# Decoder kernel: padding rows written earlier, the expert slots written out, the first loads in another order

**Trace summary.** One profiled execution on the slowest core, in us unless ns is written; L12 is line 12 of the kernel. 1 busy time (PEld: TensorE's weight loads), 2 busy tenths in 40 slices (PEclk: granted clock), 3 DMA queues, 4 the chain that ended last, 5 costly groups with the idle time before them and its releaser, 6 DMA issues.

```text
span 1327.3 us, 21298 instructions
## 1 busy us (share of the span) xinstructions
PE 1165.7 (88%) x7328; PEld 838.6 (63%) x7329; DVE 610.6 (46%) x2173; ACT 513.1 (39%) x1300; POOL 198.7 (15%) x264
## 2 busy tenths in 40 slices
PE   6989999999999999784499999994788999999985
PEld 4867777777777777453255555552555777667764
DVE  2254646465555555543111111112657666675621
ACT  3354545353535454321122222221255555455431
POOL 0101111212121121211200000002322212221000
PEclk9999999999999999876699999997689999999998
DMA  6101001020202010002111111112112123301222
GB/s 203 55 18 61 25 29 64 25 72 25 72 25 72 20 69 17 9 17 72 55 44 43 40 40 40 40 43 60 40 37 96 34 88 104 112 32 66 77 76 83
DMA packets 37400, 72.93 MB, mean 55 GB/s; under 512 B 6978, under 2 KB 22210, under 8 KB 35010
## 3 DMA queue, kind: packets, MB, share of 16 engines
q1 hardware_dynamic: 33858, 62.34, 14.0%
q0 software_dynamic: 3456, 9.44, 2.2%
HBM read 57.08 MB, written 14.68 MB: 54 GB/s over the span
## 4 chain that ended last, share of the span: by engine, by line
PE 71%; DVE 10%; issue 9%; ACT 6%; POOL 2%; DMA 1%; SPq 1%; DVEq 0%; POOLq 0%; ACTq 0%
PE bank L965 64%; PE bank L990 2%; ACT s_probs L726 2%; PE bank L1039 2%; DVE s_nmax L1627 2%; PE bank L1264 1%; PE bank L1058 1%; DVE s_x L1469 1%; DVE s_w L1801 1%; PE bank L1243 1%; ACT s_probsT L790 1%; PE bank L1093 1%; DVE s_n L1534 1%; DVE s_r L1615 1%; POOL s_w L683 1%
## 5 line engine op out<-in xcount | busy, mean ns | idle before, releaser
L965 PE MATMUL bank<-s_w,s_tT 128*128 x320 | 149.7, 611 | 13.3 <-issue 12.3
L886 ACT ACTIVATE s_w<-bank,s_mcol 128x256 f32<-128x256 f32 x256 | 97.1, 489 | 51.0 <-PE bank L965 50.6
L965 PEld LDWEIGHTS bank<-s_w,s_tT 128*128 128x128 f32 x320 | 58.2, 192 | 81.0 <-issue 80.8
L1801 DVE CUSTOM_DVE_ANT_0 s_w<-bank,s_ki 128x256 f32<-128x256 f32 x256 | 90.6, 419 | 18.0 <-PE bank L965 17.9
L726 ACT ACTIVATE s_probs<-bank,s_nmax 128x256 f32<-128x256 f32 x128 | 59.7, 475 | 83.8 <-DVE s_nmax L1627 83.8
L965 PE MATMUL bank<-s_xT,s_wq 128*128 128x256 f32 x320 | 80.2, 392 | 7.5 <-ACT s_V L736 3.3
L965 PEld LDWEIGHTS bank<-s_xT,s_wq 128*128 128x128 f32 x320 | 60.1, 196 | 19.1 <-ACT s_xT L744 4.1
L965 PE MATMUL bank<-s_probsT,s_V 128*128 128x256 f32 x256 | 68.1, 389 | 3.6 <-ACT s_probsT L790 2.9
L1627 DVE TENSOR_REDUCE s_nmax<-bank 128x2 f32<-128x512 f32 x64 | 44.0, 687 | 54.6 <-PE bank L965 54.0
L965 PE MATMUL bank<-s_KT,s_QT 128*128 128x256 f32 x256 | 66.6, 384 | 1.1 <-ACT s_probs L726 1.1
L1745 DVE TENSOR_TENSOR s_KTo<-bank,s_QTe 128x512 f32<-128x512 f32 x20 | 13.8, 692 | 112.7 <-ACT s_QTe L854 112.7
(11 more groups left out here) (289 smaller groups left out, 2365.6 us busy)
## 6 DMA issues: line engine op xcount, KB each, us to landing
s_w<-in_w SPq DMA_DIRECT2D x24, 512.0 KB, 5.6
s_w<-in_W SPq DMA_DIRECT2D x8, 1024.0 KB, 5.7
s_x<-rows_by_expert SPq DMA_DIRECT2D x40, 128.0 KB, 2.0
expert_out<-s_nT SPq DMA_DIRECT2D x40, 128.0 KB, 1.7
s_cT<-in_cT SPq DMA_DIRECT2D x16, 256.0 KB, 2.9
s_QT<-in_W SPq DMA_DIRECT2D x4, 1024.0 KB, 4.8
s_OT<-in_W SPq DMA_DIRECT2D x4, 1024.0 KB, 6.6
s_xT<-in_xT SPq DMA_DIRECT2D x8, 256.0 KB, 2.7
```

The lines of the kernel that those rows point to most:

```text
L886: ins = a.activation(ring1[4 * (Q % 2) + g][:, t, :], hs_ps[g][:, t, :], ACT.Exp, bias=mcol[:, c, t:t + 1])
L965: return pe.matmul(o, l, rh, start=(k == 0), stop=(k == n - 1))
L1801: ins = v.tensor_tensor_reduce(junk[g][:, t, :], hs_ps[g][:, t, :], mask1[:], -1.0, BIG, ALU.add, ALU.min, nmp[Q % 2][:, t, 32 * g + spare ...
```

**Old kernel.**

| what | value |
|---|---|
| median time of 3 runs | 1330.26 us |
| the profiled execution, its time and its span | 1329.09 us, 1327.3 us |
| TensorE matmul busy over the span | 1165.7 us (88%) |
| 620 to 640 us (routing of the last element, plan, zero rows) | TensorE busy 2.97 us, clock granted 0.50 |
| 675 to 895 us (slots in the loop) | TensorE busy 207.54 of 220 us, clock granted 1.00 |
| 560 to 600 us (body 8 among it) | TensorE busy 31.57 of 40 us, DMA engines busy 4% |
| routing of element 6 done (`posu` written in body 8), routing of element 7 done (body 9) | 573.46 us, 626.45 us |
| time of the chain that ended last, by engine | PE 71%, DVE 10%, issue 9%, ACT 6% |

**Reference program.**

```python
def _moe(x, gate_w, w1, w2, w3):          # x: 8*256 tokens, E = 8 experts, hidden width 512
    xf = x.reshape(-1, H)
    rw, sel = jax.lax.top_k(xf @ gate_w.T, 2)
    rw = jax.nn.softmax(rw)
    out = jnp.zeros_like(xf)
    for e in range(E):
        we = jnp.sum(jnp.where(sel == e, rw, 0.0), axis=-1)
        h = jax.nn.silu(xf @ w1[e].T) * (xf @ w3[e].T)
        out = out + h @ w2[e].T * we[:, None]
    return out
...
x = _layernorm(x + _L0_attn_ref(...)); x = _layernorm(x + _L0_xattn_ref(...))
x = _layernorm(x + _L0_ffn_ref(...))      # attention, then x + _moe(_rmsnorm(x))
x = _layernorm(x + _L1_attn_ref(...)); x = _layernorm(x + _L1_xattn_ref(...)); x = _layernorm(x + _L1_ffn_ref(...))
```

**Modification.** Four parts. (1) VectorE computes in body 8, after the routing of element 6, the row behind each expert's last row so far (`zrow`). In the same body GpSimd zeroes a part of `QT`, and SyncE writes 384 zero rows (256 + 128) for each expert from there, with eight plain DMAs of 384 KB; the scatter of element 7 waits for them. GpSimd's eight indirect writes behind the plan, and three of the plan's 14 steps, are gone. (2) There are 39 slots instead of 40, all written out; loops and the values of their counters are gone. (3) TensorE reads the expert number of slot s+1 once, before the transposes of slot s, and keeps it in a register for `slot_up` and `slot_down`; before, each of the two read it on the spot. (4) At the start xT, wk0 and wv0 are loaded first and wq0 behind them in four parts with a semaphore each; ScalarE's wait for constants moves from before the first copies to their first use. The second layer's weights are loaded in body 8 instead of after body 9.

```diff
-SLOTS = 2 * TOK // P + E
+SLOTS = (2 * TOK - E) // P + E
+NEW = S + P
...
-        zero = cW[:, 0, :]
+        zero = QT[:, 0:NEW // P, :]
...
         @block.sync
         def _(sp):
-            for t, name in ((wq0, "wq0"), (wk0, "wk0"), (wv0, "wv0")):
-                sp.dma_start(t[:], A[name]).then_inc(w0_in, 16)
             sp.dma_start(xT[:], A["xT"][0]).then_inc(xT_in, 16)
+            sp.dma_start(wk0[:], A["wk0"]).then_inc(w0_in, 16)
+            sp.dma_start(wv0[:], A["wv0"]).then_inc(w0_in, 16)
+            for k in range(0, H0 * P, 2 * P):
+                sp.dma_start(wq0[:, :, k:k + 2 * P], A["wq0"][:, :, k:k + 2 * P]).then_inc(wq_in[k // (2 * P)], 16)
...
+                if b == B:
+
+                    FA.full(sp, B - 1, XSC)
+                    for t, name in ((wq1, "wq1"), (wk1, "wk1"), (wv1, "wv1"), (wo1, "wo1")):
+                        sp.dma_start(t, A[name]).then_inc(wC_in, 16)
...
+                if b == B:
+
+                    sp.wait_ge(zeroed, 1)
+                    sp.wait_ge(zrow_ok, 2)
+                    for e in range(E):
+                        row = sp.value_load(zrow[0:1, e:e + 1], min_val=0, max_val=E * REG - NEW)
+                        sp.dma_start(rows_d[bass.ds(row, NEW)].rearrange("(k p) n -> p k n", p=P), zero).then_inc(padded, 16)
...
-            sp.wait_ge(plan, 14)
-            sp.wait_ge(padded, 16 * E)
+            sp.wait_ge(plan, 11)
             sp.wait_ge(scattered, 64 * B)
...
-                apart(sp)
-                row = sp.value_load(slot_r[0:1, bass.ds(s, 1)], min_val=0, max_val=E * REG - P)
+                row = sp.value_load(slot_r[0:1, s:s + 1], min_val=0, max_val=E * REG - P)
                 sp.dma_start(xg[p], rows_d[bass.ds(row, P)]).then_inc(xg_in[p], 16)
...
+                if b == B:
+
+                    FA.full(g, B - 1, XSC)
+                    g.memset(zero, 0.0).then_inc(zeroed, 1)
                 if has(b - 2):
 
+                    if b - 2 == B - 1:
+                        g.wait_ge(padded, 16 * E)
                     g.wait_ge(pos_ok, b - 1)
...
-            g.memset(zero, 0.0).then_inc(zeroed, 1)
-            g.wait_ge(zeroed, 1)
-            g.wait_ge(plan, 14)
-            for e in range(E):
-                g.indirect_dma_start(rows_d, bass.IndirectOffsetOnAxis(ap=padu[:, e:e + 1], axis=0),
-                                     zero, None).then_inc(padded, 16)
...
-            a.wait_ge(consts, 16)
-            a.wait_ge(l1_const, 4)
             for i in (P0, P1, P2, P3, P4):
                 copy_p(0, i)
...
-            pe.wait_ge(w0_in, 16 * 3)
-            for i in (P0, P1, P2, P3, P4):
+            for k, i in enumerate((P0, P1, P2, P3, P4)):
+                if i == P0:
+                    pe.wait_ge(w0_in, 16 * 2)
+                else:
+                    pe.wait_ge(wq_in[k - 1], 16)
                 proj(0, i)
...
-            with pe.Fori(2, SLOTS // 2 - 1) as t:
-                slots(t)
-            slots(SLOTS // 2 - 1, last=True)
-            slot_down(SLOTS - 1, 1, False)
+            slot_x(0)
+            now = expert_of(0)
+            slot_up(0, now)
+            for s in range(SLOTS):
+                if s + 1 < SLOTS:
+                    slot_x(s + 1)
+                if s > 0:
+                    slot_down(s - 1, before)
+                if s + 1 < SLOTS:
+                    following = expert_of(s + 1)
+                slot_t(s)
+                if s + 1 < SLOTS:
+                    slot_up(s + 1, following)
+                before, now = now, following
+            slot_down(SLOTS - 1, before)
...
+                        if b - 2 == B - 2:
+
+                            FA.out(v, b - 2, RANK)
+                            v.tensor_tensor(zrow_f[:], run[:], ebase[:], ALU.add).then_inc(zrow_ok, 1)
+                            v.wait_ge(zrow_ok, 1)
+                            v.tensor_copy(zrow[:], zrow_f[:]).then_inc(zrow_ok, 1)
...
-            link(v.tensor_tensor(padf[:], run[:], ebase[:], ALU.add))
-            link(v.tensor_scalar(padf[:], padf[:], pidx[:, 0:1], None, ALU.add))
-            link(v.tensor_copy(padu[:], padf[:]))
```

More of the change, by code:

```diff
@@ L225, in build @@
         rbase = sb("rbase", [P, E])
-        padf = sb("padf", [P, E])
-        padu = sb("padu", [P, E], U32)
-        pidx = sb("pidx", [P, 1])
+        zrow_f = sb("zrow_f", [P, E])
+        zrow = sb("zrow", [P, E], I32)
         inA = KTe[:].rearrange("p a b -> p (a b)")[:, 0:SLOTS * E].rearrange("p (s e) -> p s e", e=E)
@@ L260, in build @@
         w0_in = sem("w0_in")
+        wq_in = [sem(f"wq_in{i}") for i in range(4)]
         wA_in = sem("wA_in")
@@ L308, in build @@
         zeroed = sem("zeroed")
+        zrow_ok = sem("zrow_ok")
         xg_in = [sem("xg_in0"), sem("xg_in1")]
@@ L495, in _ @@
                     sp.dma_start(cT[:], A["cT"][b]).then_inc(cT_in, 16)
+                if b == B:
+                    FA.full(sp, B - 1, XSC)
+                    for t, name in ((wq1, "wq1"), (wk1, "wk1"), (wv1, "wv1"), (wo1, "wo1")):
+                        sp.dma_start(t, A[name]).then_inc(wC_in, 16)
+                    sp.dma_start(wout[:], A["wout"]).then_inc(wC_in, 16)
+                    sp.wait_ge(xb_ok, B)
+                    sp.dma_start(bout[:], A["bout"].partition_broadcast(P)).then_inc(wC_in, 16)
                 if has(b - 2):
@@ L515, in _, with slot_load, slot_store @@
             cT_load(0)
-            sp.wait_ge(plan, 14)
-            sp.wait_ge(padded, 16 * E)
+            sp.wait_ge(n2_ok, B)
+            sp.dma_start(bo1[:], A["bo1"].partition_broadcast(P)).then_inc(wC_in, 16)
+            sp.wait_ge(plan, 11)
             sp.wait_ge(scattered, 64 * B)
-            def slot_load(t, p, first):
-                s = 2 * t + p
-                if not first:
+            def slot_load(s):
+                p = s % 2
+                if s >= 2:
                     sp.wait_ge(b_x, s - 1)
-                apart(sp)
-                row = sp.value_load(slot_r[0:1, bass.ds(s, 1)], min_val=0, max_val=E * REG - P)
+                row = sp.value_load(slot_r[0:1, s:s + 1], min_val=0, max_val=E * REG - P)
                 sp.dma_start(xg[p], rows_d[bass.ds(row, P)]).then_inc(xg_in[p], 16)
-            def slot_store(t, p):
-                s = 2 * t + p
+            def slot_store(s):
                 sp.wait_ge(b_ys, s + 1)
[L534 to L551, removed]
+                sp.dma_start(y_d[s * P:(s + 1) * P], yo[s % 2]).then_inc(y_out[s % 2], 16)
+            slot_load(0)
+            slot_load(1)
+            for s in range(SLOTS):
+                if s + 2 < SLOTS:
+                    slot_load(s + 2)
+                slot_store(s)
             sp.wait_ge(hx_out, 16 * B)
@@ L615, in _ @@
             g.iota(si[:], [[1, SLOTS]], base=0, channel_multiplier=0, **big).then_inc(consts, 1)
-            g.iota(pidx[:], [[1, 1]], base=0, channel_multiplier=1, **big).then_inc(consts, 1)
             g.memset(nmp[0], 0.0).then_inc(consts, 1)
@@ L686, in _ @@
             for p in range(2):
-                g.wait_ge(y_out[p], 16 * (SLOTS // 2))
-            g.wait_ge(plan, 17)
+                g.wait_ge(y_out[p], 16 * ((SLOTS + 1 - p) // 2))
+            g.wait_ge(plan, 14)
             g.wait_ge(wC_in, 16 * 7)
@@ L799, in first_phase @@
                     if has(b - 1) and i == 9:
+                        a.wait_ge(consts, 15)
+                        a.wait_ge(l1_const, 4)
                         FA.full(a, b - 1, QM)
@@ L840, in _, with slot_x, slot_gate, slot_out @@
             a.activation(ah[:], av[:], ACT.Tanh).then_inc(consts, 1)
-            def slot_x(s, p, first):
+            def slot_x(s):
                 a.wait_ge(b_x, s + 1)
[L846 to L850, removed]
+                need(a, b_h, s - 1)
+                a.activation(xgT[s % 2], bank[s % 2][:, 0, :].rearrange("p (t n) -> p t n", t=2), ACT.Copy).then_inc(b_xs, 1)
+            def slot_gate(s):
                 a.wait_ge(b_h, s + 1)
[L852 to L856, removed]
+                need(a, b_hid, s - 1)
+                a.activation(gate[s % 2], bank[2 + 2 * (s % 2)][:].rearrange("p a b -> p (a b)"), ACT.Silu).then_inc(b_gate, 1)
+            def slot_out(s):
                 a.wait_ge(b_t, s + 1)
[L858 to L874, removed]
-                slots(t)
-            slots(SLOTS // 2 - 1, last=True)
+                need(a, b_y, s - 1)
+                a.activation(hidT[s % 2], bank[6][:].rearrange("p a (c n) -> p (a c) n", n=P), ACT.Copy).then_inc(b_ts, 1)
+            slot_x(0)
+            for s in range(SLOTS):
+                slot_gate(s)
+                if s + 1 < SLOTS:
+                    slot_x(s + 1)
+                slot_out(s)
             def exp_quad(Q):
@@ L908, in _ @@
             qq, kk = (QTe, QTo), (KTe, KTo)
-            a.wait_ge(consts, 18)
+            a.wait_ge(consts, 17)
             a.wait_ge(l1_const, 7)
@@ L1226, in second_phase @@
                     weighted(HA, q + 3)
```

(99 more changed lines are left out.)

**After the run.** The edit saved 3.0% of the run time.

The changed kernel takes 1292.06 us (median of 4 runs, 1287.48 to 1293.24) against 1330.74 us for the kernel before on the same chip; the ratio is 0.9704, with a 95% interval of 0.9678 to 0.973. The profiled execution has a span of 1289.2 us against 1327.3 us, 38.1 us less.

| point in the trace | before | after | earlier by | gained on the way |
|---|---|---|---|---|
| first matmul of the first scores starts | 22.69 | 17.96 | 4.7 | 4.7 |
| last scatter starts | 630.8 | 627.9 | 2.9 | -1.8 |
| first transpose of slot 0 | 647.99 | 633.33 | 14.7 | 11.8 |
| last matmul of the slots ends | 909.04 | 868.54 | 40.5 | 25.8 |
| end of the span | 1327.3 | 1289.2 | 38.1 | -2.4 |

A forecast was written before the change was run, and what follows sets the result against it. The prediction took TensorE to bound the kernel over most of the span, with the change acting where it waits. Its terms, 11.6 + 12 + 6.3 + 5.5 = 35.4 us, gave 1295 us, range 1287 to 1304 us.

The forecast's parts named there:

- four gains: Whole kernel: 11.6 us before the slots, 12 us from gaps, 6.3 us from one slot fewer, 5.5 us at the beginning.
- three places: Where TensorE waits and the change acts: between last scatter and first slot, in the slots, and at the kernel's beginning.
- the seam: Before the slots: the last scatter replaces the last zero write as what SyncE's loads wait for, giving 11.6 us.
- the slots: Expert slots: 6.11 us work and 0.37 us gaps each; removing most gaps gives about 12 us, one slot fewer 6.3 us.
- the start: Kernel's beginning: TensorE begins at 4.5 to 5 us and the point at 16.45 us moves to about 11, giving 5.5 us.
- The number read ahead and the missing loop remove the gaps: In the slots: both together remove most of TensorE's gaps, 36 x 0.33, about 12 us.
- The early zero writes: Body 8: eight writes of 384 KB take 15 to 25 us, off the chain, with 53 us until the last scatter.
- The way to a slower kernel: Zero writes over 90 us hold the last scatter beyond 665 us; kernel about 1335 us; chance of slower 0.02.

**Why the prediction was right, and where a term was off.**

The prediction was 1295 us with a range of 1287 to 1304 us, as the sum of four gains; the kernel took 1292.06 us. The three places were right, and so was the mechanism of the seam. The account of the slots was not: it took a busy share for a floor and came out 7.5 us too small (12 + 6.3 = 18.3 us against 25.8 us). That the sum still came out near, 35.4 us against 38.1 us between the traces, is partly luck: the start gave 0.8 us less than forecast, and 4.2 us were lost in places that the sum leaves unchanged.

**The main cause of the gain is in the slots: 25.8 of 38.1 us between the traces.** Of these about 19 us come from shorter slots, 5.88 us instead of 6.44 us on average, and 5.9 us from the slot that is left out. The slots are shorter since TensorE no longer reads the expert number, in a loop, between the transposes of the gated product and the matmuls that need it. With the read moved ahead of the transposes alone, in the kernel before and in its loop, the kernel took 0.9866 of its time, 18 us less, and each slot fell from 6.44 us on average to 5.82 us. With both reads put back on the spot in the changed kernel, it took 1315.53 us, 0.9856, 20 us more than the change. The interval of the former, 0.9843 to 0.9889, is 15 to 21 us. But the gain doesn't belong to the read alone. With no loop, both reads on the spot and the row loads in the order of the kernel before, the slots took 5.99 us on average and the kernel 1297.76 us (0.9743), 5 us more than the change. So either step takes most of the gain by itself, and their shares don't add up. The 20 us stand against the read alone only because the changed kernel also loads its rows later.

**The slots were the mis-sized term.** The step said: TensorE is busy 94.3% of the stage, so a slot holds 6.11 us of work and 0.37 us of gaps, and most of the gaps go: 12 us. The slot fell to 5.82 us in the regular case, below the "work". The busy share wasn't a floor: `slot_up`'s 3.69 us of the chain held 0.25 us in which its first weight load lay bare, because TensorE's sequencer, held by the read, hadn't issued it. After the change that load runs under the transposes and `slot_up` takes 3.44 us. The Trainium skill (TensorE: Matmul & The Clock Gate, section on the array as 16 sub-arrays) says that TensorE's queue can pull weight loads ahead of matmuls in flight; this trace agrees: the load starts at 695.84 us under transposes that end at 696.11 us, where before it started at 694.59 us, behind ones that had ended at 694.32 us.

**"The number read ahead and the missing loop remove the gaps" named two causes; either was nearly enough.** With the read ahead the loop reached 5.82 us in every slot, so the missing loop adds nothing to it. With the read left on the spot the missing loop counts: written-out slots with `slot_up`'s read on the spot took 5.96 us, looped ones 6.35 and 6.58 us in turn. That the branch makes the difference of 0.23 us between the two, and the address computed from the counter the rest, fits the pairs of the loop but was not run by itself. The Trainium skill (Runtime: NRT & Kernel Launch, section on instruction fetch) warns that a taken branch whose target lies outside the window already fetched stops the fetch, and gives this as one reason to unroll; with the read ahead the loop here showed no such stop, and its slots were even more regular (all 5.82 us) than the written-out ones (five of 6.03 to 6.29 us). Where the loop's target lay, no run here shows.

**Where the read's cost goes depends on what else holds the sequencer.** In the kernel before, the bare read was `slot_up`'s, behind a `slot_t` that waits for VectorE (the product was ready at 693.46 us and the transposes started at 693.72 us); `slot_down`'s was covered. With both put back in the changed kernel the bare one was `slot_down`'s, because `slot_x` ahead of it waited for rows: the change issues the row load of slot s+3 behind the store of slot s, where the old loop issued it ahead of that store. With the loads one place earlier, both reads on the spot cost 5 us together instead of 20 (1297.76 us, 0.9743; the interval, 0.9716 to 0.977, overlaps with the change's). The change doesn't pay for its late rows much, since it has no read behind that wait. What it does pay isn't isolated; it is at most the 2 us by which its 34 slots exceed 5.82 us each.

**The seam was right.** The prediction moved the role of the last zero write to the last scatter: 11.6 us. The traces show 11.8 us, and with the zero rows written behind the plan again the kernel took 1303.62 us (0.978) and its seam was 11.7 us longer. The loads of the second layer's weights, which the change had moved out of the seam too, stayed early in that kernel, so they have no visible part in it. The early zero writes take some 13 us (issued from 571.0 to 581.1 us, 2.8 us to land), less than the 15 to 25 us estimated, and end 44 us ahead of the last scatter (627.9 - 583.9 us) and 40 us ahead of the first one that waits for them (623.9 us). The way to a slower kernel that the prediction named, writes of 90 us, didn't come near.

**The start was a little smaller in the profiled pair, 4.7 us instead of 5.5.** TensorE began at 5.22 us, not at 4.5 to 5. The matmuls that had started at 16.45 us and were forecast for 11 us now lie in an unbroken run from 8.76 to 15.38 us; they started at about 11.9 us, an estimate from ScalarE's copy of the group ahead of them, at 11.96 us. From 9.0 to 11.5 us TensorE did two or three matmuls in each half microsecond, against four or five from there to 15 us, at a granted clock of 1.00; why stays open. With the old start put back the kernel took 1296.05 us, 0.9717 (0.9693 to 0.974), which the spread of the runs doesn't separate from the change's 0.9704. So what the start is worth to the whole kernel is seen in traces alone: the first scores start at 16.20 to 17.99 us in the five with the new start, and at 22.69, 26.86 and 27.06 us in the three with the old one. In the latter two the granted clock fell from 1.00 to 0.50 while TensorE stood. Of the 4.7 us, 2.5 us are there at the first matmul (7.68 against 5.22 us); the order of the loads and ScalarE's later wait were not run apart.

**Unpriced: 4.2 us lost between and behind these places.** 1.8 us went in the first layer's bodies and 2.4 us behind the gather. The bodies, from first to last scatter, took 467.9 to 472.7 us in the eight traces with no order by kernel: the kernel before has 467.9 us, its looped version with the read ahead, whose bodies are the same, has 471.5 us. So that is the spread of single executions. The 2.4 us are too: from the first matmul of the second layer to the end, where the eight kernels do the same, the traces took 403.1 to 409.6 us, the kernel before 403.1 us and its looped version with the read ahead 409.6 us. The 2.4 us came with a lower granted clock (0.84 against 0.91 over 40 us); what lowers it stays open.

**What to carry to other kernels.**

A value that an engine's sequencer reads from memory costs time where the sequencer reaches it late: behind a wait whose event comes just before the engine runs dry. Move the read ahead of that wait before unrolling anything; here one moved line in the loop gave 18 of the 38 us. Unrolling with the reads left where they were gave most of it too (slots of 5.99 us on average instead of 6.44 us), and lost it all again (1315.53 us) where the row loads also came later. Don't take the busy time of a stage with gaps for its floor: a bare weight load counts as busy, and goes when the gap goes. When loads and stores share one in-order queue, look how long before its use each load can start: one place in that order was worth 15 us to a kernel with reads behind the wait, and at most 2 us to one without.

**What the runs showed of the hardware that was not expected.**

- A read of one number into a TensorE register costs between nothing and some 0.7 us per slot, by its place and by the loop: 5.82 us (ahead of the wait for the product, loop or not), 5.96 us (behind that wait, constant address), 6.44 us on average (behind it, in the loop), 6.58 us on average (constant address, with `slot_down`'s read behind a wait for rows that come late).
- Undoing a change doesn't put its cost back in the old place: some 20 us came back, but ahead of another instruction and for another reason.
- At the start the granted clock fell from 1.00 (2.4 GHz) to 0.50 (1.2 GHz) in two of three traces with the old order of loads, in the middle of stops of TensorE of 4.18 and 4.95 us, and was back at 1.00 at about 23 us; windows of 5 us that mix the two levels show 0.58 to 0.74. In the third, TensorE stood for 3.29 us and the clock stayed at 1.00, as it did in the five with the new order, where no stop between the first matmul and the first scores is longer than 0.78 us.
